# Root sums, scan factors, the last weight scale and the last sweep's spacing in a relational graph convolution

## The diff under test

Four edits. (1) The factors of the scan are no longer a tile of their own of 800 elements: GpSimd writes them, in four calls between its first subtractions, into the area that the scan overwrites, 20 groups of 160 at a time. (2) The root product is loaded to a buffer by a plain DMA and added by GpSimd, where it was added by an accumulating DMA. (3) For the last matrix, TensorE's weight_max runs at unit 298 instead of 300, and VectorE's weight_scale at 299 instead of 300. (4) The last ten groups lie after units 249 to 267 instead of 249 to 270.

```diff
@@ -124,7 +124,7 @@
 
 
     AGG_AT = ([113 + g * 57 // 30 for g in range(30)] + [170 + g * 38 // 20 for g in range(20)]
-              + [209 + g * 39 // 20 for g in range(20)] + [249 + g * 24 // 10 for g in range(10)])
+              + [209 + g * 39 // 20 for g in range(20)] + [249 + g * 21 // 10 for g in range(10)])
     assert all(AGG_AT[g] >= FIRST[W_OF[SWEEPS[group(g)[0]][1] - 1] + 1] + 3 for g in range(NG)) and AGG_AT == sorted(AGG_AT)
 
     REST_AT = [AGG_AT[g] + (1 if g + 1 < NG and AGG_AT[g + 1] >= AGG_AT[g] + 2 else 0) for g in range(NG)]
@@ -308,6 +308,7 @@
         brow = early[:, 10 * D:11 * D]
         brow_gate = early[:, 0:D]
         uhl = [G[:, b, :] for b in (0, 1)]
+        root_in = [G[:, b, :].bitcast(F32) for b in (2, 3)]
         cu = [ub[:, (NS * NJ - 3 + b) % 3, :] for b in range(3)] + [G[:, 4, :].bitcast(F32)]
 
 
@@ -323,9 +324,6 @@
         hot3 = hot.rearrange("p (g c) -> p g c", g=NG)
         assert 11 * EC <= HT * HC and SCAN // 2 + SCAN // 4 <= 4 * 2 * KH * HT * P // 2
         at_i = table_i[0:EP, 0:EC]
-        FAC = NG // SN * EC
-        factors = qflat[0:EP, 11 * EC:11 * EC + FAC // 2].bitcast(BF16)
-        assert 11 * EC + FAC // 2 <= HT * HC and NG % SN == 0
 
         eflat = edges[:, :, :].rearrange("p t b -> p (t b)")
         key, packed = eflat[:, 0:EC].bitcast(F32), eflat[:, EC:2 * EC]
@@ -356,7 +354,7 @@
             "gemm_done", COPIED, EVAC, YDONE, "y_hi", *(f"y_stored{b}" for b in range(4)),
             "ring_clear", "idx_ready", *(f"gathered{b}" for b in range(RING)), "onehot_free", "tile_ready",
             *(f"u_loaded{b}" for b in range(3)), *(f"u_stored{b}" for b in range(3)),
-            "u_added", *(f"cu_loaded{b}" for b in range(4)), *(f"cu_stored{b}" for b in range(4)), *(f"cu_rooted{b}" for b in range(4)), "u_summed", "us_ready", "u_hi", "u_lo", "tanh_ready", "uT_a", "uT_b", "uT_a_out", "uT_b_out",
+            "u_added", *(f"cu_loaded{b}" for b in range(4)), *(f"cu_stored{b}" for b in range(4)), "root_loaded0", "root_loaded1", "u_rooted", "u_summed", "us_ready", "u_hi", "u_lo", "tanh_ready", "uT_a", "uT_b", "uT_a_out", "uT_b_out",
             *(f"z_loaded{b}" for b in range(NZ)), "res_ready", *(f"out_stored{b}" for b in range(NZ)))}
 
         block = ctx.enter_context(nc.Block())
@@ -593,9 +591,6 @@
                       allow_small_or_imprecise_dtypes=True).then_inc(s["consts"], 1)
             pool.iota(iota_g[:, :], pattern=[[1, NG]], base=0, channel_multiplier=0,
                       allow_small_or_imprecise_dtypes=True).then_inc(s["consts"], 1)
-            pool.memset(factors, 1.0).then_inc(s["factors_ready"], 1)
-            pool.wait_ge(s["factors_ready"], 1)
-            pool.memset(factors.rearrange("p (g c) -> p g c", c=EC)[:, :, 0:1], 0.0).then_inc(s["factors_ready"], 1)
             pool.memset(table_i[:, :], EMPTY).then_inc(s["table_clear"], 1)
             pool.memset(hT[:, A21:A22 + 1, :, :, (HT - 1) * P + PAD:HT * P], 0.0).then_inc(s["pad_clear"], 1)
 
@@ -605,8 +600,16 @@
                 pool.tensor_tensor(hilo[0:rows, i % 2, D:2 * D], hbuf[0:rows, i % 2, :], hilo[0:rows, i % 2, 0:D],
                                    ALU.subtract).then_inc(s["lo_ready"], 1)
 
+            def scan_factors(b):
+                g0, g1 = b * NG // SQ, (b + 1) * NG // SQ
+                pool.memset(scan3[:, g0:g1, 1:EC], 1.0).then_inc(s["factors_ready"], 1)
+                pool.memset(scan3[:, g0:g1, 0:1], 0.0).then_inc(s["factors_ready"], 1)
+
             for i in range(NJ):
                 split_low(i)
+                if i < 2:
+                    scan_factors(2 * i)
+                    scan_factors(2 * i + 1)
 
             pool.wait_ge(s["lnT_hi"], NJ)
             pool.wait_ge(s["lnT_lo"], NJ)
@@ -694,10 +697,9 @@
                 for n0, p0, rows in halves(*DTL[j]):
                     pool.dma_start(cu[j % NCU][p0:p0 + rows, :], u_rows[n0:n0 + rows, :]).then_inc(s[f"cu_loaded{j % NCU}"], 16)
 
-            def add_root(j):
+            def load_root(j):
                 for n0, p0, rows in halves(*DTL[j]):
-                    pool.dma_start(cu[j % NCU][p0:p0 + rows, :], root_rows[n0:n0 + rows, :],
-                                   accum_op=ALU.add).then_inc(s[f"cu_rooted{j % NCU}"], 16)
+                    pool.dma_start(root_in[j % 2][p0:p0 + rows, :], root_rows[n0:n0 + rows, :]).then_inc(s[f"root_loaded{j % 2}"], 16)
 
             pool.wait_ge(s["u_added"], NG)
             for b in range(3):
@@ -706,9 +708,16 @@
                 load_sum(j)
             for b in range(4):
                 pool.wait_ge(s[f"y_stored{b}"], 16 * NJ * 2 * (W_ROOT + 1) // 4)
+            for j in range(2):
+                load_root(j)
             for j in range(NJ):
+                u = cu[j % NCU][0:DT, :]
                 pool.wait_ge(s[f"cu_loaded{j % NCU}"], 32 * (j // NCU + 1))
-                add_root(j)
+                pool.wait_ge(s[f"root_loaded{j % 2}"], 32 * (j // 2 + 1))
+                pool.tensor_tensor(u, u, root_in[j % 2][0:DT, :], ALU.add).then_inc(s["u_rooted"], 1)
+                if j + 2 < NJ:
+                    pool.wait_ge(s["u_rooted"], j + 1)
+                    load_root(j + 2)
                 if j >= 2 and j + 2 < NJ:
                     pool.wait_ge(s[f"cu_stored{(j - 2) % NCU}"], 32 * ((j - 2) // NCU + 1))
                     load_sum(j + 2)
@@ -810,7 +819,7 @@
                     nc.scalar.activation(yhl[:, o % 4, 0, :], C[:, o % 2, :], ACT.Copy).then_inc(s["y_hi"], 1)
 
             def u_size(j):
-                act.wait_ge(s[f"cu_rooted{j % NCU}"], 32 * (j // NCU + 1))
+                act.wait_ge(s["u_rooted"], j + 1)
                 if j:
                     act.wait_ge(s["u_summed"], j)
                 nc.scalar.activation(u_abs[0:DT, :], cu[j % NCU][0:DT, :], ACT.Abs,
@@ -1044,9 +1053,9 @@
                 step(nc.vector.tensor_tensor(hot3[:, g0:g1, :], key[0:EP, :].unsqueeze(1).to_broadcast([EP, g1 - g0, EC]),
                                              iota_g[0:EP, g0:g1].unsqueeze(2).to_broadcast([EP, g1 - g0, EC]), ALU.is_equal,
                                              saturate=False))
-                dve.wait_ge(s["factors_ready"], 2)
+                dve.wait_ge(s["factors_ready"], 2 * (b * SQ // SN + 1))
                 part = scan[:, g0 * EC:g1 * EC]
-                nc.vector.tensor_tensor_scan(out=part, data0=factors, data1=hot[:, g0 * EC:g1 * EC], initial=0.0,
+                nc.vector.tensor_tensor_scan(out=part, data0=part, data1=hot[:, g0 * EC:g1 * EC], initial=0.0,
                                              op0=ALU.mult, op1=ALU.add).then_inc(s["scan_ready"], 1)
 
             def positions(b):
@@ -1272,10 +1281,8 @@
                     sum_quadrants(w, c)
                 if n in TOPS:
                     weight_top(TOPS[n])
-                if TOPS.get(n - 3, W_GU) < W_GU:
+                if n - 3 in TOPS:
                     weight_scale(TOPS[n - 3])
-                if TOPS.get(n - 4) == W_GU:
-                    weight_scale(W_GU)
                 for w, c in LOWS.get(n, ()):
                     low_weights(w, c)
                 if n in POSITIONS_AT:
@@ -1416,10 +1423,8 @@
                     winograd(n)
                 if n == 0:
                     weight_max(0, 1)
-                if TOPS.get(n - 2, W_GU) < W_GU:
+                if n - 2 in TOPS:
                     weight_max(TOPS[n - 2])
-                if TOPS.get(n - 4) == W_GU:
-                    weight_max(W_GU)
                 if n == TOTALS_AT:
                     totals()
                 if n == BOUNDS_AT:
```

## What the kernel has to compute

```python
def _rgcn(x, edge_index, edge_type, weight, root, bias):
    src, dst = (edge_index[0], edge_index[1])
    msgs = x[src]
    out = x @ root + bias
    for r in range(weight.shape[0]):
        mask = (edge_type == r).astype(x.dtype)
        sums = jax.ops.segment_sum(msgs * mask[:, None], dst, num_segments=n)
        cnt = jax.ops.segment_sum(mask, dst, num_segments=n)
        mean = sums / jnp.maximum(cnt, 1.0)[:, None]
        out = out + mean @ weight[r]
    return out
u = _rgcn(h, ...)                    # h = relu(layernorm(x))
z = jnp.concatenate([u, h], axis=1) @ w_gate + b_gate
out = x + (jnp.tanh(u) * z + h * (1.0 - z))
```

## Where the time went without the edit

| | |
|---|---|
| median of three runs | 1342.49 us (1341.99 to 1345.34) |
| profiled execution | 1341.99 us, span 1340.2 us |
| TensorE, matmul | 1264.4 us busy, 94% |
| VectorE | 931.4 us, 70% |
| ScalarE | 425.6 us, 32% |
| GpSimd | 754.8 us, 56% |
| 1040 to 1340 us: TensorE's waits on ScalarE's transposed u (hT, L838) | 9.3 us in 3 |
| 1040 to 1340 us: on VectorE's addition of a group (L1207) | 4.2 us in 3 |
| 1040 to 1340 us: on VectorE's finish of the last product (hT, L1180) | 2.9 us in 2 |

### One profiled run, no edit

The page is one execution under the profiler, slowest core; times in us unless marked ns, Lnnn a source line. Parts: engine busy times, 40 slices in busy tenths (PEclk is TensorE's granted clock), DMA queues, the critical chain, the costliest instruction groups (busy, mean ns, idle before and its releaser), DMA issues.

```text
span 1340.2 us, 19956 instructions
## 1 busy us (share of the span) xinstructions
PE 1264.4 (94%) x6167; PEld 638.9 (48%) x6167; DVE 931.4 (70%) x1296; ACT 425.6 (32%) x526; POOL 754.8 (56%) x841
## 2 busy tenths in 40 slices
PE   4899999999999999999999999999999989988998
PEld 2454444444444444544455445544544444434565
DVE  5789798486556767776676667666676667766886
ACT  5562223234324423222322223222311211766200
POOL 3322078787878856686688666877686653121000
PEclk9999999999999999999999999999999999999999
DMA  6561134251134258776776988698877997798977
GB/s 232 175 238 53 43 106 130 52 176 47 39 103 126 62 181 273 217 220 222 252 225 191 328 262 283 220 304 270 263 248 231 345 336 189 214 248 247 247 229 214
DMA packets 111323, 269.44 MB, mean 201 GB/s; under 512 B 21526, under 2 KB 22029, under 8 KB 111236
## 3 DMA queue, kind: packets, MB, share of 16 engines
q1 hardware_dynamic: 75204, 175.64, 39.6%
q0 software_dynamic: 36032, 92.64, 24.7%
HBM read 199.47 MB, written 87.30 MB: 214 GB/s over the span
## 4 chain that ended last, share of the span: by engine, by line
PE 66%; DVE 11%; DMA 9%; issue 8%; ACT 3%; POOL 2%; DVEq 0%; POOLq 0%; SPq 0%; ACTq 0%
PE ps L1365 55%; PE ps L1327 10%; DMA early<-y_rows,pair 4%; DMA early<-u_rows 2%; DVE hT L1044 1%; DVE W L996 1%; DMA W<-in_L_gnn_weight_dram 1%; POOL onehot L660 1%; DVE early L1207 1%; ACT W L760 1%; DMA u_rows<-early 1%; DMA W<-in_L_gnn_w_gate_dram 1%; POOL early L652 1%; DVE hT L1049 1%; ACT peek_out L727 1%
## 5 line engine op out<-in xcount | busy, mean ns | idle before, releaser
L1365 PE MATMUL ps<-W,hT 128*128 128x512 f16 (+2 forms) x4740 | 1062.1, 381 | 11.7 <-DVE W L996 8.2
L1365 PEld LDWEIGHTS ps<-W,hT 128*128 128x128 f16 (+2 forms) x4740 | 474.4, 103 | 524.1 <-issue 17.5
L623 POOL DMA_INDIRECT table_rows<-edges,early x160 | 244.5, 1528 | 115.3 <-issue 115.3
L652 POOL DMA_INDIRECT early<-y_rows,pair x192 | 233.5, 1216 | 75.8 <-PE ps L1330 33.7
L1327 PE MATMUL ps<-early,onehot 128*125 x768 | 197.1, 383 | 29.9 <-POOL onehot L660 9.7
L660 POOL TENSOR_SCALAR onehot<-iota_d,pair 128x125 f16<-128x125 f16 x180 | 154.3, 857 | 94.0 <-DMA early<-y_rows,pair 88.2
L810 ACT ACTIVATE yhl<-early 128x512 f16<-128x512 f32 x100 | 62.8, 628 | 304.5 <-DVE early L1118 177.8
L996 DVE SCALAR_TENSOR_TENSOR W<-W,wsc 128x2048 f16<-128x2048 f32 x62 | 145.6, 2350 | 17.1 <-ACT W L760 17.1
L760 ACT ACTIVATE W<-W,wsc 128x2048 f16<-128x2048 f32 x62 | 122.7, 1991 | 94.7 <-DVE W L1012 54.5
L1327 PEld LDWEIGHTS ps<-early,onehot 128*125 x768 | 102.2, 136 | 102.4 <-issue 53.4
L727 ACT ACTIVATE peek_out<-W 128x1024 bf16<-128x1024 f32 x80 | 84.2, 1053 | 134.2 <-DMA W<-in_L_gnn_weight_dram 62.7
(11 more groups left out here) (191 smaller groups left out, 839.3 us busy)
## 6 DMA issues: line engine op xcount, KB each, us to landing
y_rows<-yhl SPq DMA_DIRECT2D x144, 256.0 KB, 2.7
W<-in_L_gnn_weight_dram SPq DMA_DIRECT2D x30, 1024.0 KB, 8.1
u_rows<-early SPq DMA_DIRECT2D x50, 448.0 KB
early<-u_rows SPq DMA_DIRECT2D x30, 448.0 KB
W<-in_L_gnn_w_gate_dram SPq DMA_DIRECT2D x8, 1024.0 KB, 8.8
early<-in_x_dram SPq DMA_DIRECT2D x9, 512.0 KB, 5.8
hs_rows<-early SPq DMA_DIRECT2D x9, 512.0 KB, 4.1
root_rows<-yhl SPq DMA_DIRECT2D x18, 256.0 KB, 6.5
```

The costliest lines, as they stand in the source:

```text
L623: pool.indirect_dma_start(out=table_rows, out_offset=bass.IndirectOffsetOnAxis(ap=at_i[:, c:c + 1], axis=0), in_=packed[0:EP, c:c + 1], in ...
L652: pool.indirect_dma_start(out=G[:, b, :], out_offset=None, in_=y_rows[i], in_offset=bass.IndirectOffsetOnAxis(ap=idx[:, b, :], axis=0), bo ...
L1365: last = nc.tensor.matmul(ps[0:rows, n % 4, :], hT[:, m, v_h, k, n0:n0 + rows], Wh[MAT[w][c]][:, v_w, k, :], start=(first and v_h + v_w == ...
```

## Forecast, written ahead of the run

TensorE is busy 1264.4 of 1340.2 us, so only adding or removing its waits counts. Terms of +0.5 (start), +3 (last sweep), -2.7 (scale) and 0 (root) sum to +0.8 us: 1343.2 us, range 1337.0 to 1349.0 us.

## On the chip

New time over old: 1.0104, so slower.

The changed kernel takes 1355.08 us (median of four, 1353.9 to 1357.79); the kernel before, timed beside it, 1342.24 us. The ratio is 1.0104, with a 95% interval of 1.0079 to 1.013: slower by 1.0%, or 14 us, and above the range that was given (1337.0 to 1349.0 us). Thirty executions of the changed kernel are on record in all, 1351.3 to 1364.5 us, with a median of 1356.5 us.

The account below looks back on a forecast made before the run.

Parts of the forecast that it names:

- the start: First units: GpSimd's larger memsets of scan factors fit idle stretches but delay the low halves of h; +0.5 us.
- the last sweep: Last aggregation sweep: partial-sum round trips of about 26 us serve three steps, so TensorE's waits on the addition grow; +3 us.
- the earlier scale: The end: with the last weights' scale earlier, ScalarE's 2.90 us wait goes and all behind it shifts; -2.7 us.
- the root addition: Root sums by load and GpSimd addition: 2 to 4 us per tile on an idle engine, due later than ready; 0.
- all behind it shifts: The end: once ScalarE's wait for the scale goes, everything after it comes earlier; part of the -2.7 us term.
- The strongest other way: Sweep spacing costs nothing as loads shorten, and the scale's 2.7 us bring another 2 us at the tail: 1337.5 us; faster 0.22.
- The rival that was priced: The strongest case for the other side: free sweep spacing and more waits saved at the tail, 1337.5 us; chance of faster 0.22.

## Looking back

### Why the prediction was wrong

The forecast was 1343.2 us, no change that counts; the measured time is 1355.08 us, +1.04% (0.79 to 1.30%), or 14 us. The sum was +0.5 us for the start, +3 for the last sweep, -2.7 for the earlier scale and 0 for the root addition. Made alone, the closer spacing of the last ten groups costs 0.55% (7.4 us), the scan factors written in place 0.22% (3.0 us), the earlier scale and the root addition together 0.26% (3.5 us): 13.9 us, against 14 us for all at once. The agreement is closer than the intervals allow one to claim (4.3 to 10.5, -0.3 to +6.3 and 0.9 to 6.0 us). The forecasts of the sweep and of the end lie outside these intervals; the +0.5 us of the start lies inside, and there the trace decides.

**Main cause: the tighter last sweep, 7.4 us of the 14.** The forecast saw that the sweep was bound by round trips of partial sums, 8.7 us a step against 8.5 taken, and then priced only +3 us for "more waits". That term was mis-sized, and it is the step that failed. If round trips set the length, the sweep lasts as long as before, and all three units of product taken out of it (3 x 2.61 = 7.8 us) are paid behind it. So it was in the profiled execution of the changed kernel: 78.5 us from first to last addition before, 78.7 us after, and 8.0 us lost between the starts of units 249 and 272. Of these, 5.2 us are more waits and 2.3 us instructions that ran at the lower clock right behind a wait of 5.11 us. In two other profiled executions with the closer spacing the sweep did become shorter, to 74.6 and 75.2 us, and 3.9 and 4.5 us were lost. So the cost runs from half of the work taken out to the whole of it, and the timed runs of the spacing alone put it at 7.4 us. With the loads of partial sums left out the same ten additions took 68.1 us. That shows that the loads hold the sweep back; how much of it is the wait for each load and how much the load on the queues was not separated.

The forecast also put a round trip, which serves three steps, at about 26 us, from a store of 8.94 us, a load of 12.76 us and an addition. With 1.28 us for the addition these make 23.0 us. The chain passes more: a weight split of 2.5 us in VectorE's list, for which the issuing engine waits, and the issue of both transfers. From the addition at 1029.09 us to the one three steps on, at 1057.80 us, which this chain links, it is 28.7 us in the kernel before, and again 28.7 us in the changed one (1033.50 to 1062.19 us).

**The start: the step looked at the wrong engine.** The claim was that GpSimd's four memsets of about 3 us fit into its idle stretches. They did: some 2.75 us each, and no subtraction was late for them. But the forecast read a 4.07 us subtraction (2.13 elsewhere) only as "VectorE slows GpSimd", and did not ask what VectorE would suffer. Its write of a 128x128 maximum stood 4.30 and 5.09 us instead of 0.29, inside the chain maximum, scale, weights that lets TensorE begin, and unit 1 started 5.8 us late. The cause is the form of that instruction beside a memset: written by scalar_tensor_tensor it took 0.29 us with the memsets in place. With the factors alone, the delay was 5.4 us at unit 1 and 3.0 us in the total.

The Trainium skill, "SBUF — State Buffer", section "Who interferes with whom", says that VectorE in its two-port mode and GpSimd share a port pair, that "Whoever issues first gets the shared pair for the whole instruction; the other **fully blocks** (not throttle)", and that an instruction with two SBUF inputs does not contend with a GpSimd instruction that only writes. The traces agree on which form stands: 4.30 us for the one and 0.29 us for the other beside the same memsets. They show a longer stop than one instruction, though: the write began at 13.03 us, the memset that was running ended at 14.36 us, and the write ended at 17.33 us.

**The scale: the wait went, the time hardly moved.** The mechanism of the -2.7 us was ScalarE's wait of 2.90 us for the scale. With this edit alone that wait was gone and TensorE's wait behind it fell from 4.23 to 2.06 us. The time moved by -0.7 us, within the noise (-3.9 to +2.7 us). The trace shows a gain of 2.0 us from unit 272 on, and where some of it went: the first tile's inputs came from memory at 1243.72 us against 1243.92, and TensorE waited 2.14 us there instead of 0.94. The weak step is "all behind it shifts": these loads came when they had come before. Why they came no earlier was not tested. In the full change even the wait stayed: ScalarE waited 3.08 us for the scale, for the reason that follows.

**The root addition was not free.** The term was 0, as GpSimd idles there and each tile is due later than it is ready. That looked at GpSimd's time alone: while GpSimd adds two SBUF tensors, some of VectorE's instructions on SBUF are stretched. Weight splits of 2.35 us took up to 4.75, and with scale and root edits only, TensorE waited 3.14 us for a transposed tile. In the full change a tile's addition stretched VectorE's by 2.0 us and another the write of the scale by 1.0 us, right in front of the ScalarE wait that the earlier scale was to remove. The stretch from unit 272 to the last unit became shorter by 2.0 us with the earlier scale alone, and longer by 2.3, 5.3, 5.2 and 3.9 us in the four profiled executions that have the root addition too; in the two with neither edit it moved by -0.9 and +0.8 us. The same section of the Trainium skill says that an instruction of VectorE with two SBUF inputs contends with a GpSimd instruction that reads SBUF; the trace agrees (2.65 against 0.69 us). How the 4 us of this edit divide between the stretched instructions and the load that replaced the accumulating one was not separated.

**The strongest other way** was put at 1337.5 us, shorter loads and more gained at the tail. The loads on the chain of the sweep took 12.8 and 10.3 us before and 11.4 and 11.6 us after, so nothing came of it. The rival that was priced lay on the fast side, while by the medians and the traces every term came out slower than forecast.

### What to carry to other kernels

When a stretch is bound by a latency chain, moving work of the busy engine out of it shortens it by less than that work, or not at all: here half of it to the whole was paid again behind it, so price up to the full amount. When work is put on GpSimd, idle time there is half of the question; list what VectorE runs beside it, which operands that has, and whether any of it stands in the chain to TensorE. And a wait taken away at one engine is worth only what the next arrival (here a load from memory) lets through.

### What the runs showed of the hardware

A VectorE instruction can stand through several GpSimd instructions: in the changed kernel the write of the maximum that began at 13.03 us, inside the first memset, ended at 17.33 us, behind the second pair, though GpSimd went from one memset to the next at 14.29 us. Two instructions of one form can fare differently: with the maximum written by scalar_tensor_tensor, inside one memset (14.29 to 17.08 us), a tensor_scalar of 128x1 took 0.14 us at 14.98 us, and the next one, of 128x3 at 15.15 us, took 2.07. Shape is the difference that the rows show; it was not tested alone. The scan ran in place, factors and output in the same bytes, at 1824 ns as before.
